# Final stage of a post-norm attention + MoE block moved between the expert tiles, with tiles ordered by batch

## The edit

1. `tab` is ordered by the batch that a tile completes, then by expert. VectorE works it out with the slots on 128 partitions; TensorE transposes its two columns, behind shared chunk `NEARLY`, and VectorE copies them to one partition. `at_b` keeps the counts behind each batch for it.
2. After 24, 40 and 56 tiles (`COMPLETE`) the picks of batches 0, 1 and 2 are loaded, and the steps of their final stage stand between later tiles of GpSimd, VectorE and ScalarE (`FINAL_AT`); SyncE stores batches 0 and 1 in the loop, batch 2 behind it. Batch 3 is finished behind the last tile, in two halves.
3. The first picks go to the memory of `x1_all`, the second ones to that of `qkv` and `a_work`, in place of the attention buffers that also hold the tile buffers.
4. The hardware loops over the shared chunks and the expert tiles become straight-line code on every engine.

```diff
--- before.py
+++ after.py
@@ -189,6 +189,13 @@
 HBUF = 4
 XTBUF = 4
 NTAB = ETILES
+NGROUP = BATCH * EXPERTS
+UNITS_F = [slice(TILES * u, TILES * (u + 1)) for u in range(BATCH - 1)] + [
+    slice(ALL_TILES - TILES, ALL_TILES - HALF), slice(ALL_TILES - HALF, ALL_TILES)]
+COMPLETE = [-(-(TOP_K * TILES * (u + 1) + EXPERTS - 1) // XBUF) * XBUF for u in range(BATCH - 1)]
+FINAL_AT = {(u, step): COMPLETE[u] + after for u in range(BATCH - 1)
+            for step, after in (("add", 6), ("sum", 7), ("mean", 8), ("subtract", 9), ("square", 10), ("variance", 12),
+                                ("rstd", 13), ("scale0", 14), ("scale1", 14), ("scale2", 15), ("scale3", 15))}
 WORDS = TILES * HEADS * STACK // 2
 PAD_TILES = NTAB - PICKS // SLOTS
...
+        tiles_i = plan_part(40, [BATCH, EXPERTS], I32)
+        tiles_in = plan_part(72, [BATCH + 1, EXPERTS])
+        upto_g = plan_part(112, [NGROUP + 1])
+        base = plan_part(145, [NGROUP + 1])
+        delta = plan_part(178, [2, NGROUP])
+        passed = plan_part(242, [2, NGROUP])
+        tri_w = plan_part(306, [BATCH + 1, EXPERTS, EXPERTS])
         tab = sb("tab", [1, 2, NTAB], I32)
         fill_at = sb("fill_at", [1, EXPERTS], I32)
 
...
-        y_k = [m[:].rearrange("p (t d) -> p t d", d=E) for m in (qt_mem, kt_mem)]
+        first_y = x1_all[:].rearrange("p (t d) -> p t d", d=E)
+
+        def second_y(tiles):
+
+            if tiles.start < 3 * TILES:
+                return qkv[:].rearrange("p g t m -> p (g t m)")[:, E * tiles.start:E * tiles.stop].rearrange(
+                    "p (t d) -> p t d", d=E)
+            return a_work[:, tiles.start - 3 * TILES:tiles.stop - 3 * TILES, :]
 
 
...
             def load_tile(s, k):
 
-                row = sp.value_load(tab[0:1, 1, bass.ds(s, 1)], min_val=0, max_val=ROWS - SLOTS)
+                row = sp.value_load(tab[0:1, 1, s:s + 1], min_val=0, max_val=ROWS - SLOTS)
                 sp.dma_start(x_rows[:, k, 0:ROW], rows[bass.ds(row, SLOTS), :]).then_inc(tile_loaded[k], 16)
+
+            def load_picks(u):
+                for k in range(TOP_K):
+                    first = k * BATCH * SEQ + P * UNITS_F[u].start
+                    dst = first_y[:, UNITS_F[u], :] if k == 0 else second_y(UNITS_F[u])
+                    sp.dma_start(dst, picked[first:first + P * (UNITS_F[u].stop - UNITS_F[u].start), :].rearrange(
+                        "(t p) d -> p t d", p=P)).then_inc(y_loaded[u], 16)
+
+            def store_out(u):
+                sp.wait_ge(f_ready, u + 1)
+                sp.dma_start(out_v[:, UNITS_F[u], :], xs[:, UNITS_F[u], :]).then_inc(out_stored, 16)
 
             for k in range(XBUF):
                 load_tile(k, k)
-            with sp.Fori(0, ETILES // XBUF - 1) as i:
+            for i in range(1, ETILES // XBUF):
                 for k in range(XBUF):
 
-                    sp.wait_ge(y_stored[k], 16 * (i + 1))
-                    sp.sem_inc(waited_sp, 1)
-                    load_tile(XBUF * (i + 1) + k, k)
+                    sp.wait_ge(y_stored[k], 16 * i)
+                    load_tile(XBUF * i + k, k)
+                for u in range(BATCH - 1):
+                    if XBUF * i == COMPLETE[u]:
+                        load_picks(u)
+                    if XBUF * i == COMPLETE[u] + 2 * XBUF:
+                        store_out(u)
 
 
             for k in range(XBUF):
                 sp.wait_ge(y_stored[k], 16 * (ETILES // XBUF))
-            for u in range(BATCH):
-                for k in range(TOP_K):
-                    base = k * BATCH * SEQ + u * SEQ
-                    sp.dma_start(y_k[k][:, TILES * u:TILES * (u + 1), :],
-                                 picked[base:base + SEQ, :].rearrange("(t p) d -> p t d", p=P)).then_inc(y_loaded[u], 16)
-            for u in range(BATCH):
-                sp.wait_ge(f_ready, u + 1)
-                sp.dma_start(out_v[:, TILES * u:TILES * (u + 1), :],
-                             xs[:, TILES * u:TILES * (u + 1), :]).then_inc(out_stored, 16)
-            sp.wait_ge(out_stored, 16 * BATCH)
+            load_picks(BATCH - 1)
+            load_picks(BATCH)
+            for u in range(BATCH - 1):
+                if COMPLETE[u] + 2 * XBUF >= ETILES:
+                    store_out(u)
+            store_out(BATCH - 1)
+            store_out(BATCH)
+            sp.wait_ge(out_stored, 16 * len(UNITS_F))
 
@@ -747,9 +790,16 @@
 
 
             pe.wait_ge(x1_kept, BATCH + 1)
-            with pe.Fori(NEARLY, NSHARED) as i:
+            for i in range(NEARLY, NSHARED):
                 shared("hidden", i)
                 shared("out", i)
+                if i == NEARLY:
+                    pe.wait_ge(c_free, NC_USE * BATCH)
+                    pe.wait_ge(table_made, 1)
+                    for k in range(2):
+                        last = nc.tensor.transpose(ps[0:1, BANK_C, NTAB * k:NTAB * (k + 1)], tab_col[0:NTAB, k:k + 1],
+                                                   id_f[0:NTAB, 0:NTAB])
+                    last.then_inc(table_ps, 1)
 
...
             expert_xt(0, 2)
             expert_hidden(0, 1)
-            with pe.Fori(0, ETILES // XBUF - 1) as i:
-                expert_tiles(i, False)
-            expert_tiles(ETILES // XBUF - 1, True)
+            for m in range(ETILES):
+                if m + 3 < ETILES:
...
             def final_square(u):
                 act.wait_ge(f_centred, u + 1)
-                nc.scalar.activation((y, c_work)[u % 2][:], y_k[0][:, TILES * u:TILES * (u + 1), :],
+                tiles = UNITS_F[u]
+                nc.scalar.activation((y, c_work)[u % 2][:, 0:tiles.stop - tiles.start, :], first_y[:, tiles, :],
                                      ACT.Square).then_inc(f_squared, 1)
 
-            def final_scale(u):
-
-                act.wait_ge(f_rstd, u + 1)
-                for t in range(TILES * u, TILES * (u + 1)):
-                    last = nc.scalar.activation(xs[:, t, :], y_k[0][:, t, :], ACT.Copy, scale=f_stat[:, 2, t:t + 1])
-                last.then_inc(f_ready, 1)
-
-            for u in range(BATCH):
-                final_square(u)
-                if u:
-                    final_scale(u - 1)
-            final_scale(BATCH - 1)
+            def final_scale(u, part, parts):
+
...
+                if part == 0:
+                    act.wait_ge(f_rstd, u + 1)
+                for t in range(start, start + n):
+                    last = nc.scalar.activation(xs[:, t, :], first_y[:, t, :], ACT.Copy, scale=f_stat[:, 2, t:t + 1])
+                if part == parts - 1:
+                    last.then_inc(f_ready, 1)
+
+            for m in range(ETILES):
...
+            for u in range(BATCH - 1):
+                for part in range(4):
+                    if FINAL_AT[u, f"scale{part}"] >= ETILES:
+                        final_scale(u, part, 4)
+            final_square(BATCH - 1)
@@ -1028,31 +1084,35 @@
             round_(BATCH, False, False, True)
 
 
-            with pool.Fori(0, ETILES // XBUF) as i:
-                for k in range(XBUF):
-                    pool.wait_ge(xy_copied, XBUF * i + k + 3)
-                    pool.sem_inc(waited, 1)
-                    nc.gpsimd.indirect_dma_start(
-                        out=picked, out_offset=bass.IndirectOffsetOnAxis(
-                            ap=x_rows[:, k, E:E + 1].bitcast(U32), axis=0),
-                        in_=x_y[:, k, :], in_offset=None).then_inc(y_stored[k], 16)
             def add_second(u):
 
-                tiles = slice(TILES * u, TILES * (u + 1))
+                tiles = UNITS_F[u]
                 pool.wait_ge(y_loaded[u], 32)
-                nc.gpsimd.tensor_tensor(y_k[1][:, tiles, :], y_k[1][:, tiles, :], xs[:, tiles, :],
-                                        ALU.add).then_inc(y_summed, 1)
+                nc.gpsimd.tensor_tensor(second_y(tiles), second_y(tiles), xs[:, tiles, :], ALU.add).then_inc(y_summed, 1)
 
             def finish(u):
-                tiles = slice(TILES * u, TILES * (u + 1))
+                tiles = UNITS_F[u]
                 pool.wait_ge(f_var, u + 1)
-                nc.gpsimd.tensor_tensor(f_stat[:, 2, tiles], f_stat[:, 1, tiles], minus_half[:, 0:TILES],
-                                        ALU.pow).then_inc(f_rstd, 1)
+                nc.gpsimd.tensor_tensor(f_stat[:, 2, tiles], f_stat[:, 1, tiles],
+                                        minus_half[:, 0:tiles.stop - tiles.start], ALU.pow).then_inc(f_rstd, 1)
+
             pool.wait_ge(sy_added, ALL_TILES // CT + 1)
-            for u in range(BATCH):
-                add_second(u)
-            for u in range(BATCH):
-                finish(u)
+            for m in range(ETILES):
+                k = m % XBUF
+                pool.wait_ge(xy_copied, m + 3)
+                nc.gpsimd.indirect_dma_start(
+                    out=picked, out_offset=bass.IndirectOffsetOnAxis(
+                        ap=x_rows[:, k, E:E + 1].bitcast(U32), axis=0),
+                    in_=x_y[:, k, :], in_offset=None).then_inc(y_stored[k], 16)
```

(238 more changed lines are left out.)

13 lines of the change are left out of this document (5 added, 8 removed).

## What the kernel has to compute

```python
x = _layernorm(x + attn_ref(x, ...), axis=-1)
x = _layernorm(x + ffn_ref(x, ...), axis=-1)

def ffn_ref(x, ...):
    probs = softmax(x @ w_router.T)
    vals, idx = top_k(probs, 2)                   # 8 experts
    gates = sum(one_hot(idx, 8) * vals[..., None], axis=-2)
    acc = gelu(x @ Ws1.T + bs1) @ Ws2.T + bs2     # shared expert, D_FF = 512
    h = gelu(einsum("btd,efd->btef", x, W1) + b1)
    y = einsum("btef,edf->bted", h, W2) + b2
    acc = acc + einsum("bted,bte->btd", y, gates)
    return SCALE * acc
```

## Baseline

| | |
|---|---|
| time, median of 3 | 804.1 us (800.18 to 807.9) |
| the profiled execution's own time | 799.53 us |
| its span | 797.6 us |
| TensorE / VectorE / ScalarE / GpSimd busy | 81% / 63% / 60% / 35% of the span |
| mean granted clock of TensorE | 0.935 |
| expert tiles: first transpose to last scatter | about 609 to 756 us of the span |
| final stage: first load of picks to the end | 756.2 to 797.6 us |

### Its profile

The page is one execution under the profiler, slowest core; times in us unless marked ns, Lnnn a source line. Parts: engine busy times, 40 slices in busy tenths (PEclk is TensorE's granted clock), DMA queues, the critical chain, the costliest instruction groups (busy, mean ns, idle before and its releaser), DMA issues.

```text
span 797.6 us, 14453 instructions
## 1 busy us (share of the span) xinstructions
PE 643.5 (81%) x4811; PEld 351.1 (44%) x4811; DVE 504.1 (63%) x1267; ACT 479.9 (60%) x1108; POOL 275.3 (35%) x228
## 2 busy tenths in 40 slices
PE   2506888889998889998888998879898999999600
PEld 2201212223343323433332333446667999999600
DVE  4594687766988767898755566412452666565365
ACT  0305877888876778776788776632524555555315
POOL 4301110106104365113543032633440444444463
PEclk9956999999999999999999998999999999999955
DMA  7919001190020490010580000530011222222163
GB/s 193 136 32 169 17 1 27 23 164 1 1 28 1 64 177 1 1 28 1 96 144 2 1 1 9 158 100 1 18 48 47 67 70 66 67 62 70 50 208 105
DMA packets 108246, 48.94 MB, mean 61 GB/s; under 512 B 74183, under 2 KB 103410, under 8 KB 108178
## 3 DMA queue, kind: packets, MB, share of 16 engines
q1 hardware_dynamic: 103590, 39.09, 24.9%
q0 software_dynamic: 4352, 8.99, 3.4%
q10 hardware_dynamic: 252, 0.19, 0.1%
HBM read 20.00 MB, written 12.53 MB: 41 GB/s over the span
## 4 chain that ended last, share of the span: by engine, by line
PE 50%; DVE 21%; ACT 14%; issue 5%; POOL 4%; DMA 3%; DVEq 1%; SPq 1%; ACTq 0%; POOLq 0%
ACT probs L848 12%; PE ps L587 11%; PE ps L764 7%; PE ps L772 7%; PE ps L570 5%; PE ps L655 4%; PE ps L706 3%; PE ps L649 3%; DVE ps L1220 2%; DVE ps L1215 2%; PE ps L615 2%; PE ps L599 2%; POOL rows L1003 2%; DVE qk_n L1124 1%; PE ps L699 1%
## 5 line engine op out<-in xcount | busy, mean ns | idle before, releaser
L848 ACT ACTIVATE probs<-ps 128x512 f32<-128x512 f32 (+2 forms) x640 | 308.4, 575 | 115.0 <-DVE ps L1215 71.0
L587 PE MATMUL ps<-probs,v_one 128*9 128x512 f32 (+3 forms) x1536 | 167.0, 507 | 25.6 <-ACT probs L848 23.0
L570 PE MATMUL ps<-qt_mem,kt_mem 64*128 64x512 bf16 (+3 forms) x768 | 123.0, 336 | 41.4 <-DMA qt_mem<-mem 30.4
L1215 DVE TENSOR_TENSOR ps<-ps,mem 128x240 f32<-128x240 f32 (+1 forms) x320 | 100.2, 381 | 37.0 <-PE ps L570 36.1
L1035 POOL DMA_INDIRECT picked<-kt_mem,qt_mem x72 | 69.2, 961 | 94.6 <-DVE kt_mem L1441 93.1
L570 PEld LDWEIGHTS ps<-qt_mem,kt_mem 64*128 64x128 bf16 x768 | 32.2, 94 | 154.9 <-ACT probs L848 90.9
L1003 POOL DMA_INDIRECT rows<-stage,idx x64 | 62.8, 982 | 65.7 <-DVE idx L1324 47.4
L1220 DVE TENSOR_TENSOR ps<-ps,mem 128x256 f32<-128x256 f32 (+1 forms) x128 | 63.6, 543 | 29.4 <-PE ps L570 28.8
L587 PEld LDWEIGHTS ps<-probs,v_one 128*9 128x9 f32 x1536 | 23.6, 88 | 81.9 <-ACT probs L848 55.9
L1441 DVE TENSOR_SCALAR kt_mem<-ps,qt_mem 128x128 f32<-128x128 f32 x72 | 25.2, 350 | 49.6 <-PE ps L772 49.6
L882 ACT ACTIVATE mem<-ps,kt_mem 128x128 f32<-128x128 f32 x144 | 40.9, 370 | 25.7 <-PE ps L764 25.7
(11 more groups left out here) (195 smaller groups left out, 1058.5 us busy)
## 6 DMA issues: line engine op xcount, KB each, us to landing
qt_mem<-rows SPq DMA_DIRECT2D x72, 65.0 KB, 1.9
mem<-in_moe_w SPq DMA_DIRECT2D x2, 2048.0 KB, 14.0
xs<-in_x SPq DMA_DIRECT2D x4, 512.0 KB, 6.9
qt_mem<-picked SPq DMA_DIRECT2D x4, 512.0 KB, 5.9
kt_mem<-picked SPq DMA_DIRECT2D x4, 512.0 KB, 5.9
out<-xs SPq DMA_DIRECT2D x4, 512.0 KB, 3.2
mem<-bias_line SPq DMA_DIRECT2D x8, 240.0 KB, 9.5
picked<-kt_mem,qt_mem POOLq DMA_INDIRECT x72, 2.2
```

What stands on the lines that cost most here:

```text
L570: nc.tensor.matmul(ps[:, BANK_SCORES + unit % SCORE_SLOTS, cols], k_t[part, g, j // CT, at_k:at_k + P], q_t[part, g, qc, at_q + lo:at_q + ...
L587: mm = nc.tensor.matmul(ps[32 * h:32 * h + HD + 1, BANK_O, lo:CHUNK], v_one[:, 2 * g + h // 2, j, h % 2, :], probs[:, unit % PROB_SLOTS, a ...
L848: nc.scalar.activation(probs[:, slot, cols], ps[:, bank, cols], ACT.Exp).then_inc(exp_done, 1)
L1215: nc.vector.tensor_tensor(bank, bank, bias_near[:, first, off:off + hi - lo], ALU.add).then_inc(near_added, 1)
```

## Measured

The edit cost 1.5% of the run time.

The changed kernel takes 813.92 us (median of 4, 810.5 to 816.91) against 802.44 us before (median of 4 in the same comparison). The ratio is 1.0147, with a 95% interval of 1.0101 to 1.0193: it is slower, by 1.0 to 1.9%. The profiled execution took 816.91 us, its span is 815.1 us.

A forecast was written before the change was run, and what follows sets the result against it. It took the expert stage as bound by TensorE (19.64 of 20 us busy), with TensorE idle in the final stage. Sum: 804.1 - 22 - 5 + 15 + 5 = 797, said as 795 us for overlapping stalls; range 783 to 806.

The forecast's parts named there:

- The tail: Behind the last scatter: one batch in two halves, about 19 us in place of 41.4, which removes 22 us.
- The loops: Shared chunks and expert tiles: straight-line code removes a pause of 0.6 to 0.8 us each eight tiles, some 5 us.
- The plan: Working out the tile order: ends when the first late shared chunk does, as before, so it costs nothing.
- The steps: Expert tile stage: final work of three batches between the tiles costs 5 us a batch, 15 us in all.
- VectorE's room: Expert tile stage: VectorE is free for about 0.75 us a tile, while a 128x1024 step takes 1.22 us.
- strongest way to the other side: Tile stage: loads, add and VectorE steps stall TensorE successively, 10 us or more a batch, plan slightly late: 812 us.
- The transfers: Tile stage: picks and output stores go down the same queue ahead of row loads, 5 us in all.
- The 1.5 us to spare: Tile stage: row buffers come round with about 1.5 us to spare, read from one short wait for a row load.

## Looking back

### Why the prediction was wrong

The prediction was 795 us, faster; the kernel took 813.92 us, slower by 1.0 to 1.9%. The step that failed is the price of three batches of final work inside the tile stage: 5 us a batch were forecast for the steps, and they cost 9.9.

**The main cause.** In the changed kernel the steps of the final stage, put between the tiles at the chosen tile numbers, hold TensorE up by more than the shorter tail gives back. With the steps alone in the loop, without loads and stores, the tile stage took 168.7 us against 139.1 us with everything behind the tiles: 29.6 of the 41.2 us that the stage of the changed kernel has above that of the kernel with everything behind the tiles. The tail shrank by only 22.4 us.

**The tail: right.** The forecast was 22 us less, for one batch in two halves; the trace shows 43.7 us before and 21.3 us after, from the last scatter to the end.

**The loops: right, as far as shown.** Some 5 us less were forecast for straight-line code. With the new order, plan and straight-line code alone the tile stage went from 144.7 to 139.1 us, and the kernel took 0.994 of its time before; the straight-line code was not run without the new order.

**The plan: right.** It was forecast to cost nothing; it takes 7.4 us where it took 7.3.

**The steps: wrong, 15 us forecast, 29.6 us measured.** The forecast was 5 us a batch: the work of 1.22 us a step beyond VectorE's room, and one wait for the add. For steps in good places that is about right: with all steps at later tiles and no transfers in the loop they cost 14.1 us, 4.7 us a batch, with 7.6 us of short waits of TensorE for VectorE's row copy among them. What was under-sized or left out are the long waits between engines. Each engine works through its list in order, so a step that it meets before its input is there stops all tiles behind it. Two places do that:

- VectorE's sum stands one tile behind GpSimd's add of 2.37 us. VectorE waits 1.96 us, then adds for 1.23 us, and the row copy comes only after that; TensorE stands idle for 2.83 us. The forecast named this wait, but put it, with all the work, at 5 us a batch.
- ScalarE takes the gelu of a tile two tiles before VectorE scales its output. It met the square and the first scaling before VectorE and GpSimd had done the steps ahead of them. For batch 0 it waited 7.83 us for the subtraction and 5.76 us for the power step (GpSimd's, which gives the scale), with a gelu behind it. TensorE waited 10.0 us in three times for the gelu; the forecast doesn't mention ScalarE. With only ScalarE's steps (and the two between them) moved to later tiles, these waits are gone.

With all of these steps later the stage is 14.5 us shorter and the kernel takes 802.0 us, 1.0013 of the time before (0.9985 to 1.0042). How much of the 14.5 us belongs to either place isn't settled. Moving ScalarE's steps alone took away 10.0 us of waits for the gelu and gave only 4.6 us of stage, as the waits for row loads grew from 7.6 to 11.7 us; the other order was not run.

The forecast's own strongest way to the other side was 10 us or more a batch and 812 us, with a chance of 0.15 for anything slower by over 1%. The size came true. Its reason did in part: the add and VectorE's steps do stall TensorE, but ScalarE isn't in it, and the plan isn't late.

**The transfers: under-sized, 5 us forecast, 8.4 us measured** with the loads alone in the loop. The forecast took 2 us off its sum because stalls would partly overlap; measured, loads, steps and stores together cost 3.2 us more than the loads alone and the steps alone. The reason given was one queue. The trace shows more: beside the first load of picks a scatter of GpSimd's own queue, issued at 666.59 us, landed after 5.64 us, where the median is 2.4, and the row load behind it took 3.29 us in place of 1.9. In the chain of waits of the changed kernel:

```profile
666.59 5.64 DMA picked<-kt_mem,qt_mem
...
672.96 3.29 DMA qt_mem<-rows
```

A row buffer has to pass both, so it came 3.2 and 1.4 us late, and TensorE waited 1.55 us for it. The 1.5 us to spare that the forecast took rested on a single wait of 0.3 us, which shows no such size. In the Trainium skill, the page "DMA: Bandwidth & Descriptors", section "Issuing engines are not separate DMA queues", says that transfers from SyncE and GpSimd run on the same 16 DMA engines and interleave, whoever starts them. By that rule the slow scatter beside a load from another queue is to be expected, and this trace agrees.

**The clock.** Some long stalls of TensorE had a second price that the sum had no term for. After the 2.83 us of waiting eight matmuls took 2.05 us where they take 1.06 us, and the granted clock of 680 to 690 us was 0.83, against 1.00 in the undisturbed tiles. Twice the duration is what the lower of the clock's two levels, 1.2 in place of 2.4 GHz, gives. The clock doesn't fall behind every stall: after 2.59 us of waiting for the gelu the next eight took 1.16 us, at a granted clock of 1.00. For the whole tile stage, first with everything behind the tiles, then in the changed kernel (TensorE's matmuls are the first busy time, the clock is the third number from the end):

```profile
613.00:754.00 141.00, 137.33 (x1224) 136.67 (x1224) 82.43 (x214) 81.86 (x288) 81.91 (x72) 1.00 0.23 68
613.50:795.00 181.50, 149.88 (x1224) 144.94 (x1224) 97.67 (x231) 90.34 (x315) 96.97 (x78) 0.95 0.26 75
```

TensorE is busy 12.6 us longer with the same 1224 instructions, and its waits add up to 30.0 us in place of 1.2. Together they give 41.4 us, within 0.2 us the whole loss of the stage. With all steps later and no loads in the loop the clock stayed at 1.00 and the same instructions took 141.0 us, so an estimate of the clock's part is the difference to 149.9, some 9 us.

The sum as measured, for the spans of the two profiled executions: +4.3 ahead of the tiles, within what kernels with the same code up to there differ by; -5.6 for order, plan and loops, +29.6 for the steps, +8.4 for the loads and +3.2 for the stores and for what all cost together in the tile stage; -22.4 in the tail; 17.5 us in all.

### What to carry to other kernels

Work that is moved from a tail into a pipelined loop must be placed by the time at which each engine meets it, not by one tile number for all: write down for each engine how many tiles it runs ahead, and put every step where its input is already there, since an in-order engine that waits stops every tile behind the step. Count beside it the work beyond the busiest follower's room (4.7 us a batch here, with the steps in later places) and the transfers that lengthen a buffer's round trip. Look at the queue of the transfers in the same way: a store that waits for a result (0.7 us here) holds up the loads behind it. With all steps later the exchange was only even here (802.0 against 801.09 us in the same comparison): the 14.1 us of steps and 8.4 us of loads that were left are as much as the 22.4 us that the tail gave.

### What the runs showed of the hardware

- A weight copy of VectorE that takes 0.69 us alone took 2.58 us when it began 0.36 us behind the start of GpSimd's add of 2.37 us, and ended 0.57 us behind the end of the add. In the Trainium skill, the page "Trainium Architecture — The Big Picture", section "What this means for kernel authors", calls the port pair that VectorE and GpSimd share an exclusive lock and not a split of bandwidth. By that rule the copy waits for the rest of the add rather than running at half speed beside it, and this trace agrees: at half speed it would have ended before the add did.
- TensorE's waits for row loads were 5.7 us with loads alone, 7.6 in the changed kernel, 9.4 with all steps later and 11.7 with only ScalarE's steps later. A row load of 65 KB, 1.9 us in the median, took 3.8 us behind a store and two loads of 512 KB each on the same queue.
- TensorE's clock fell to its lower level behind a stall of 2.83 us (0.50 from 686.0 to 687.2 us of the changed kernel) and stayed at 1.00 behind one of 2.59 us (702 to 706 us).
- The pause of a hardware loop came once in eight tiles, 0.7 us on average on VectorE (6.7 us in 9 times), of which TensorE waited about 0.4 us; in straight-line code the undisturbed tiles came every 1.9 us without a gap.
